# A state-space layer with a ternary feed-forward: the per-head y product is issued one head later

## What was changed

In the loop the matmuls `tail_y` of head h-3 are issued where those of head h-2 were; after the loop three of them follow in place of two. The scan and the product with C (`tail_vg`) stay where they were.

```diff
             if h > 1:
                 tail_vg(h - 2)
-                tail_y(h - 2)
+            if h > 2:
+                tail_y(h - 3)
             for q in (2 * h + 2, 2 * h + 3):
...
         tail_vg(H - 2)
+        tail_y(H - 3)
+        tail_vg(H - 1)
         tail_y(H - 2)
-        tail_vg(H - 1)
         tail_y(H - 1)
```

## The program it belongs to

```python
B_ssm, C_ssm = ssm_params[..., :n], ssm_params[..., n:2*n]
delta = softplus(delta_bias[..., :, None] + B_ssm[..., None, :])
def step(hst, d_t):
    hst = exp(d_t * A) * hst + d_t * d_t
    return hst, hst
_, hs = lax.scan(step, h0, moveaxis(delta, 1, 0))
y = einsum('blhn,bln->blh', hs, C_ssm)
...
return ((y[..., None] + xg * Dp).reshape(b, l, dm) * gate) @ Wo
```

## The kernel as it stood

| | |
|---|---|
| time, median of 3 runs | 3380.47 us (3377.83 to 3454.3) |
| the profiled execution | 3383.35 us; span of its slowest core 3381.8 us |
| busy over the span | PE 50%, DVE 45%, ACT 28%, POOL 18% |
| head loop, 720 to 800 us: busy | PE 29.07, DVE 46.92, ACT 39.24, POOL 26.66 us of 80 |
| same stretch: granted TensorE clock, DMA share, GB/s | 0.50, 0.49, 105 |
| scan L547, x32 | mean 6859 ns |
| multiplication L589, x64 | mean 1221 ns; idle before it 255.6 us in all, waiting for PE L582 |
| reduction L609, 800 to 1300 us, x15 | mean 2254 ns |
| ScalarE for one head | L613 2 x 1910, L604 2 x 1049 with 2 x 186 to read the sum, L622 1894, L624 2002 ns |
| GpSimd L551, L567, L627 | means 2338, 564 (one issue), 3794 ns |

### Its profile

The page is one execution under the profiler, slowest core; times in us unless marked ns, Lnnn a source line. Parts: engine busy times, 40 slices in busy tenths (PEclk is TensorE's granted clock), DMA queues, the critical chain, the costliest instruction groups (busy, mean ns, idle before and its releaser), DMA issues.

```text
span 3381.8 us, 23057 instructions; the slowest of 8 cores (3341.2 to 3381.8 us)
## 1 busy us (share of the span) xinstructions
PE 1685.7 (50%) x6432; PEld 651.6 (19%) x6432; DVE 1526.2 (45%) x1416; ACT 937.4 (28%) x1045; POOL 600.0 (18%) x264
## 2 busy tenths in 40 slices
PE   2221353333333283777777777760000029999942
PEld 1100110000000131333232223220000004444421
DVE  4566335665565031222222222228999923333345
ACT  3101044444544010000222222221111145464322
POOL 0000013333433000000333333323333300000000
PEclk9999975555555697888888888875555559999965
DMA  3100134444543505111222222213333355555234
GB/s 114 50 25 25 17 79 108 100 99 100 123 100 87 100 1 99 31 41 59 100 100 100 100 100 100 100 69 119 120 112 116 117 192 182 184 187 183 81 150 162
DMA packets 129723, 340.84 MB, mean 101 GB/s; under 512 B 17664, under 2 KB 68992, under 8 KB 114080
## 3 DMA queue, kind: packets, MB, share of 16 engines
q1 hardware_dynamic: 114144, 287.78, 24.4%
q0 software_dynamic: 15456, 51.58, 9.3%
HBM read 290.10 MB, written 100.66 MB: 116 GB/s over the span
## 4 chain that ended last, share of the span: by engine, by line
PE 47%; DVE 23%; issue 12%; DMA 10%; ACT 4%; POOL 2%; DVEq 1%; SPq 0%; ACTq 0%; POOLq 0%
PE pmA L819 14%; PE pmA L1015 13%; DVE p_h L547 6%; DMA p_s<-s1Tsc 4%; PE pmA L734 4%; PE pmA L698 3%; PE pmA L558 3%; PE pmA L582 3%; DVE p_t L948 2%; DVE p_t L955 2%; POOL p_yp L551 2%; PE pmC L401 2%; DMA p_WB<-Wg 1%; DMA p_WB<-Wo 1%; DVE p_v L952 1%
## 5 line engine op out<-in xcount | busy, mean ns | idle before, releaser
L1015 PE MATMUL pmA<-p_k2g,p_s 128*128 128x512 bf16 x2048 | 460.6, 382 | 488.3 <-ACT p_s L1004 488.3
L819 PE MATMUL pmA<-k1T,p_s 128*128 128x512 bf16 x2048 | 487.4, 397 | 176.0 <-DMA p_s<-s1Tsc 176.0
L1015 PEld LDWEIGHTS pmA<-p_k2g,p_s 128*128 128x128 bf16 x2048 | 191.8, 98 | 758.2 <-issue 549.6
L558 PE MATMUL pmA<-p_yp,Est_t 128*32 128x512 f32 x128 | 114.6, 1051 | 360.5 <-POOL p_yp L551 360.5
L844 POOL TENSOR_TENSOR p_acs<-p_acs,p_h 128x1024 f32<-128x1024 f32 x63 | 213.1, 3382 | 442.7 <-ACT p_h L834 442.7
L819 PEld LDWEIGHTS pmA<-k1T,p_s 128*128 128x128 bf16 x2048 | 200.0, 101 | 464.3 <-issue 270.5
L827 DVE TENSOR_TENSOR p_h<-pmA,p_a1b 128x512 f32<-128x512 f32 x128 | 88.5, 691 | 391.5 <-PE pmA L819 391.5
L1029 DVE TENSOR_TENSOR p_S<-p_S,pmA 128x1024 f32<-128x1024 f32 x112 | 136.7, 1221 | 260.6 <-PE pmA L1015 260.6
L547 DVE TENSOR_TENSOR_SCAN p_h<-p_a,p_d 128x2048 f32<-128x2048 f32 x32 | 219.5, 6859 | 13.6 <-POOL p_d L627 13.6
L830 ACT ACTIVATE p_hg<-p_h,p_b1c 128x512 f32<-128x512 f32 x128 | 92.4, 722 | 468.6 <-DVE p_h L827 468.6
L959 DVE SCALAR_TENSOR_TENSOR p_k<-p_t,p_int 128x1024 bf16<-128x1024 f32 x64 | 210.2, 3284 | 11.3 <-DVE p_t L955 11.2
(11 more groups left out here) (161 smaller groups left out, 1865.7 us busy)
## 6 DMA issues: line engine op xcount, KB each, us to landing
p_w<-w2T SPq DMA_DIRECT2D x64, 1024.0 KB, 5.4
p_w<-w1T POOLq DMA_DIRECT2D x64, 512.0 KB, 8.1
s1Tsc<-p_w SPq DMA_DIRECT2D x256, 128.0 KB, 5.1
p_s<-s1Tsc SPq DMA_DIRECT2D x16, 2048.0 KB, 9.1
hgsc<-p_hg SPq DMA_DIRECT2D x64, 512.0 KB, 2.6
p_hg<-hgsc SPq DMA_DIRECT2D x64, 512.0 KB, 3.5
p_xb<-x_sh SPq DMA_DIRECT2D x16, 1024.0 KB, 6.4
k2Tsc<-p_k SPq DMA_DIRECT2D x64, 256.0 KB, 2.1
```

What stands on the lines that cost most here:

```text
L558: bld.op(TE, lambda e, h=h, tc=tc, ypt=ypt: e.matmul(pyv[tc][0:32, :], Est[:, h * 32:(h + 1) * 32], ypt[:, tc * 512:(tc + 1) * 512], start ...
L819: bld.op(TE, lambda e, k=k, icl=icl, tc=tc, pb=pb, sb_=sb_: e.matmul(pb[:, 0:512], sb_[:, k * 512 + icl * 128:k * 512 + (icl + 1) * 128], ...
L1015: bld.op(TE, lambda e, ic=ic, ds=ds, tc=tc, pb=pb, kg=kg, s2b=s2b: e.matmul(pb[:, tc * 512:(tc + 1) * 512], s2b[:, ic * 2048 + ds * 128:ic ...
```

## Expected

The head loop was bound by VectorE waiting on broadcasts queued behind the y product in TensorE; 31 intervals x (19.5 - 13.8) = 177 us saved, all on the path, giving 3203 us, between 3150 and 3250.

## On the chip

Run time went down by 6.1%.

The changed kernel took 3171.44 us (median of 8 runs), the one before 3375.0 us: a ratio of 0.9394, 95% interval 0.9379 to 0.941, or 204 us less. The forecast was 3203 us, between 3150 and 3250.

The account below looks back on a forecast made before the run.

Parts of the forecast that it names:

- The main cause: Head loop, TensorE's in-order queue: next head's broadcasts stand behind the waiting y product, so VectorE idles 5.08 us, 8.90 next head.
- VectorE's work: Head loop: VectorE does about 14.5 us of work in a head of 19.5 us and waits for the rest.
- The collision of scan and squaring: Head loop: if the scan no longer collides with GpSimd's squaring, it takes 4.42 rather than 7.58 us; VectorE's sum is 11.2.
- 13.8 us a head: Head loop after the change: length taken for a head, against 19.5 before, over 31 intervals, saving 177 us.
- the 14.4 that VectorE alone would need: Head loop, VectorE with the long scan: 1.22 + 2.1 (second broadcast) + 1.22 + 7.58 + 2.25 = 14.4 us.
- The loop that takes over: Squaring 3.6, product 2.34, load issue 0.6, load 7.4, reduction 2.25, ScalarE 10.3: 26.5 us over two heads, 13.3 a head.
- slower transfers: Head loop: more than 13.3 us a head if loads slow down, as the transfers' share rises from 0.49 to about 0.7.
- the prediction's reading: GpSimd in the loop that takes over: squaring, then product (2.34 us), come ahead of the load's issue (0.6 us).
- The way in which the gain could have failed: GpSimd's w1 loads wait for stores; if latency grew to 20 us a head, time stays 3380 us; within 2% chance 0.06.
- The order after the loop: Tail after the last head: changes by a few us at most.

## Review

### Why the prediction was right

The forecast was 177 us saved and 3203 us, between 3150 and 3250; measured were 204 us and 3171.44 us.

**The main cause was named, and the runs show it.** TensorE works through its queue in order, and the gain is a wait that left this queue. Before the change, the y matmuls of a head waited there for GpSimd's product of the scan just made, and the next head's broadcast matmuls, which had no need of it, stood behind them, with VectorE idle until they ran. With the y matmuls of 30 of the 32 heads left out of the old kernel and its loads and stores unchanged, the time was 3171.88 us, that of the changed kernel (3171.44 us), where all of them still run. So the loads and stores did not pace the loop before, and the gain is the wait in the queue and not the matmuls' 3.6 us; delayed by a head, they run under the scan and are free. TensorE's clock isn't behind it either: without those matmuls the granted clock in the loop was 0.50, against 0.51 before and 0.59 after the change, at the same time as the changed kernel's. With only one of two broadcasts moved ahead of the y matmuls, 88 of the 204 us came. Of the about 14.5 us that the prediction called VectorE's work, 2.1 are the wait for the second broadcast, which stayed (2.12 us after the change); the wait that went was 6.16 us in most heads.

**The collision of scan and squaring went with it.** The prediction left open whether the scan would fall from 7.58 to 4.42 us, yet its 13.8 us a head is less than the 14.4 that VectorE alone would need with the long scan: it took for granted, without a reason, that the collision would go. Its median is 4.417 us after the change, against 7.571. The trace gives the reason. The squaring waits for ScalarE's five steps and starts 10.33 us after the reduction's end, before (720.56 to 730.89) and after (811.03 to 821.36). The scan used to start 10.64 us after it, in the squaring's first moments:

```profile
718.31 2.25 DVE L609 TENSOR_REDUCE aw<-p_w 128x1 f32<-128x2048 bf16 x1
...
730.89 3.59 POOL L627 TENSOR_TENSOR p_d<-p_d 128x2048 f32<-128x2048 f32 x1 [8.83 <-ACT p_a L624]
...
731.20 7.57 DVE L547 TENSOR_TENSOR_SCAN p_h<-p_a,p_d 128x2048 f32<-128x2048 f32 x1
```

With the wait gone it starts 4.38 us after it (815.41) and is over before the squaring begins. So this isn't a second cause beside the first: with the y matmuls left out of the old loop and nothing else changed, the scan's median fell to 4.418 us too. Taking the collision out alone, by squaring on ScalarE, gave 84 us; the wait remained and the head took 17.22 us in place of 20.37. That 84 us is therefore what the collision costs while the wait stands. It must not be added to the 88 us of one broadcast moved ahead: there the scan was short as well, but the squaring took 7.80 us in the median and still held up the product.

The Trainium skill, "SBUF — State Buffer", section "Who interferes with whom", says that a VectorE instruction with two SBUF inputs contends with a GpSimd instruction that reads SBUF, and that the port pair they contend for is an exclusive lock. The trace agrees: the scan, both inputs in SBUF, takes 4.42 us alone, and 7.57 when it starts at 731.20 with 3.28 us of the squaring still to run, near the 3.28 + 4.42 = 7.70 of a full wait; where the scan was first, the squaring takes 6.69 and not 3.59. The multiplication, one of whose inputs lies in PSUM, took its 1.21 us at 810.95 in the middle of a squaring.

**The loop that takes over was named too, but sized too long.** The prediction put squaring, product, load issue, load, reduction and ScalarE's work at 26.5 us over two heads, 13.3 a head, and allowed 13.8. Measured: load 6.70, reduction 2.30, ScalarE 10.09 (811.12 to 821.21), squaring 3.56, product 2.29 to the next issue, and 0.3 of hand-overs, 25.26 us, or 12.6 a head; over the loop, 12.53. Three terms make up nearly all of the difference. The load: 7.4 us was the median of all loads, but the one that closes the loop is the first of the two that a head issues, and it landed in 6.6 us in the median (5.4 to 8.6). The load's issue, 0.6 us, was counted beside it, though the time to landing is counted from the issue. And 0.5 us a head was added for slower transfers. Loads did slow down a little: the first of a head took 5.4 us in the median on the profiled core before, the second 8.5, and after the change 6.6 and 9.2; over the eight cores the medians of the first load were 5.2 to 6.7 us before and 6.0 to 6.7 after, while the DMA share rose from 0.49 to 0.74 (0.7 was forecast). But the 7.4 us, too long for that load to begin with, had already covered this. The saving forecast as 31 x 5.7 = 177 us came out as 31 x 6.98 = 216.5 in the profiled pair and as 204 us between the medians; hence 3171 and not 3203 us.

**The chain of waits misleads at one place, and the prediction's reading held.** The prediction had GpSimd's product, and not a store, ahead of the load. The chain of waits of the changed kernel goes from a store's landing (825.91) to the next load (827.21) with 1.26 us called issue. GpSimd was busy with its product from 824.92 for 2.34 us, until the load was issued; the store had landed 1.3 us earlier and was not what held it. Issuing that load ahead of the product brought the head to 11.80 us and the time to 3142.36 us. VectorE's own cycle, 1.21 + 2.11 + 1.22 + 4.42 + 2.26 = 11.2 us and more where the scan meets the squaring again (5.79 us in every second head), then sets the pace.

**The way in which the gain could have failed** was that loads and stores would slow down until they took 20 us a head. At 167 GB/s in place of 105 they did not. The order after the loop, given a few us at most, showed none: changed alone, the ratio was 1.0013 (0.9986 to 1.0041).

### What to carry to other kernels

Where an engine's queue holds an instruction that waits for the newest result of another engine, look at what stands behind it: if that has its inputs already, delay the waiting instruction by one step (the buffers here already allowed it) and count the wait as gain, with the work that it held up, down to the next loop that sets a pace. To price that loop, take the duration of the very transfer that closes it, not the median of its kind, and don't add the issue to a time that is counted from the issue. Where shortening a wait moves two instructions apart or together that slow each other, work out when each of them will start. A collision between VectorE and GpSimd shifts with the timing: a short scan in one variant can mean a long GpSimd instruction, and only the length of the whole cycle tells what it costs.

### What the hardware showed that was not expected

Which of the two pays for the collision depends on which started first. Before, the squaring was mostly ahead (730.89, the scan 731.20), and the scan took over 7.2 us in 24 of 32 heads. At 872.43 the scan was first and took 4.42, and the squaring took 6.70:

```profile
873.54 6.70 POOL L627 TENSOR_TENSOR p_d<-p_d 128x2048 f32<-128x2048 f32 x1 [8.84 <-ACT p_a L624]
```

That head's broadcasts ran at a higher granted clock (0.69 from 864 to 873 us, where 0.50 was usual), the first one in 1.12 us in place of 1.83, and so the scan came 9.22 us after the reduction's end, ahead of the squaring's 10.33. The head was hardly shorter (next scan after 19.2 us, where 20.37 was usual), since the product waits for GpSimd then.

The second surprise is how much transfer fits in: the loop moved 164 GB/s in place of 106 with the same instructions, and the median first load of a head still took at most 6.7 us on any core.
